# Rounded rows and remainders stacked 32 partitions apart, one product for two

### What is the reference?

```python
xn = layernorm(x)
x = x + gnn0(xn, edges) + mix0(xn)            # 3 diffusion steps; linear attention
x = x + ffn0(layernorm(x))                    # 16 experts, 2 chosen
xn = layernorm(x)
x = x + gat1(xn, edges) + mix1(xn)            # two graph attention layers; linear attention
x = x + moe1(layernorm(x))                    # 8 experts, 2 chosen

def _gat_conv(x, src, dst, W, a_s, a_d, b, concat):
    h = (x @ W).reshape(n, H, C)
    alpha_s = einsum('nhc,hc->nh', h, a_s)
    alpha_d = einsum('nhc,hc->nh', h, a_d)
    logits = leaky_relu(alpha_s[src] + alpha_d[dst], 0.2)
    alpha = _segment_softmax(logits, dst, n)
    out = segment_sum(h[src] * alpha[:, :, None], dst, num_segments=n)
    ...

def _moe(x, Wr, br, W1, b1, W2, b2):
    ...
    h = gelu(einsum('ecd,edf->ecf', expert_in, W1) + b1[:, None, :])
    expert_out = einsum('ecf,efd->ecd', h, W2) + b2[:, None, :]
    contrib = expert_out[where(keep, slot, 0)]
    y = zeros((N, d)).at[tok].add(contrib * w_norm[:, None])
```

### Which lines change?

The rounded rows stand on partitions 0 and up of one tensor, their remainders on partitions 32 and up; the selectors are written at both places; the rows between are zero. One product over 32 + k partitions replaces the two over k. For the last bias, the gates' rounded rows are copied a second time to partition 64 and up, and the bias stands there as rounded, rounded, remainder, so that one product replaces three.

```diff
-        b_down_hi = sb("b_down_hi", [EXPERTS[1], D], f32r)
-        b_down_lo = sb("b_down_lo", [EXPERTS[1], D], f32r)
+        LOW = 32
+        b_down = sb("b_down", [2 * LOW + EXPERTS[1], D], f32r)
-        pick = sb("pick", [2 * H, 2 * H, P], f32r)
-        spread = sb("spread", [EXPERTS[0], 8, 2, FF], f32r)
+        pick = sb("pick", [LOW + 2 * H, 2 * H, P], f32r)
+        spread = sb("spread", [LOW + EXPERTS[0], 8, 2, FF], f32r)
...
+        stacked = sb("stacked", [2 * LOW + EXPERTS[1], 2, N], f32r)
+        alT, mT, gateT = stacked[:, 1, :], stacked[:, 0, :], stacked[:, 1, :]
...
# GpSimd, at the start, ahead of the first `consts`
+            then(nc.gpsimd.memset(stacked[:, :, :].bitcast(f32), 0.0))
+            then(nc.gpsimd.memset(b_down[:, :].bitcast(f32), 0.0))
             nc.gpsimd.memset(ctxbd[:, :, :], 0.0).then_inc(consts, 1)
...
             then(nc.gpsimd.memset(spread[:, :, :, :].bitcast(f32), 0.0))
-            fill(spread[:, :, :, :], 0, [[-2, 8], [-1, 2], [0, FF]], 1)
+            for p in (0, LOW):
+                fill(spread[p:p + EXPERTS[0], :, :, :], 0, [[-2, 8], [-1, 2], [0, FF]], 1)
             then(nc.gpsimd.memset(pick[:, :, :].bitcast(f32), 0.0))
-            nc.gpsimd.affine_select(out=pick[:, :, :], ...
+            fill(pick[0:2 * H, :, :], 0, [[-1, 2 * H], [0, P]], 1)
+            low = pick[LOW:LOW + 2 * H, :, :]
+            nc.gpsimd.affine_select(out=low, ...
                 .then_inc(selectors_ready, 1)
...
# ScalarE, the gates
+                if L:
+                    act.wait_ge(gateT_rounded, L + 1)
+                    copy(gateT[2 * LOW:2 * LOW + EXPERTS[1], :], gateT[0:EXPERTS[1], :].bitcast(f32))\
+                        .then_inc(gate_copied, 1)
...
# VectorE: the bias of the last layer (the remainders of the rows go to partition 32 and up likewise)
-            go(V.tensor_copy(b_down_hi[:, :], b_down1))
+            go(V.tensor_copy(b_down[0:EL, :], b_down1))
+            V.tensor_copy(b_down[LOW:LOW + EL, :], b_down1).then_inc(b_down_ready, 1)
             settle()
-            V.tensor_tensor(b_down_lo[:, :], b_down1, b_down_hi[:, :].bitcast(f32), ALU.subtract)\
+            V.tensor_tensor(b_down[2 * LOW:2 * LOW + EL, :], b_down1, b_down[0:EL, :].bitcast(f32), ALU.subtract)\
...
# TensorE
-            def selected(dst, selector, rows_hi, rows_lo):
+            def selected(dst, selector, rows):
-                mm(dst, selector, rows_hi, start=True, stop=False)
-                return mm(dst, selector, rows_lo, start=False, stop=True)
+                return mm(dst, selector, rows, start=True, stop=True)
...
-                    mm(dst, alT_hi[0:k, cols], pick[0:k, 0:k, 0], start=True, stop=False)
-                    ins = mm(dst, alT_lo[0:k, cols], pick[0:k, 0:k, 0], start=False, stop=True)
+                    ins = mm(dst, alT[0:LOW + k, cols], pick[0:LOW + k, 0:k, 0], start=True, stop=True)
...
+            pe.wait_ge(gate_copied, 1)
             for t in range(T):
                 dst = bank[3 + t][:, :]
                 cols = slice(t * P, (t + 1) * P)
-                g_hi, g_lo = gateT_hi[0:EXPERTS[1], cols], gateT_lo[0:EXPERTS[1], cols]
-                mm(dst, g_hi, b_down_hi[:, :], start=False, stop=False)
-                mm(dst, g_hi, b_down_lo[:, :], start=False, stop=False)
-                mm(dst, g_lo, b_down_hi[:, :], start=False, stop=False)
+                mm(dst, gateT[:, cols], b_down[:, :], start=False, stop=False)
```

More of the change, by code:

```diff
@@ L250, in gps_two_layers @@
         waT_full, waT_ready = sem("waT_full"), sem("waT_ready")
+        gate_copied = sem("gate_copied")
         w_high, w_low, v_low = sem("w_high"), sem("w_low"), sem("v_low")
@@ L356, in _ @@
             then(nc.gpsimd.memset(spread[:, :, :, :].bitcast(f32), 0.0))
-            fill(spread[:, :, :, :], 0, [[-2, 8], [-1, 2], [0, FF]], 1)
+            for p in (0, LOW):
+                fill(spread[p:p + EXPERTS[0], :, :, :], 0, [[-2, 8], [-1, 2], [0, FF]], 1)
             then(nc.gpsimd.memset(pick[:, :, :].bitcast(f32), 0.0))
-            nc.gpsimd.affine_select(out=pick[:, :, :], in_=pick[:, :, :].bitcast(f32), compare_op=ALU.not_equal,
+            fill(pick[0:2 * H, :, :], 0, [[-1, 2 * H], [0, P]], 1)
+            low = pick[LOW:LOW + 2 * H, :, :]
+            nc.gpsimd.affine_select(out=low, in_=low.bitcast(f32), compare_op=ALU.not_equal,
                                     fill=1.0, base=0, pattern=[[-1, 2 * H], [0, P]], channel_multiplier=1)\
@@ L441, in gateT_part @@
                 act.wait_ge(gateT_full, L + 1)
-                copy(gateT_hi[0:EXPERTS[L], :], bank[b][0:EXPERTS[L], 0:N]).then_inc(gateT_rounded, 1)
+                copy(gateT[0:EXPERTS[L], :], bank[b][0:EXPERTS[L], 0:N]).then_inc(gateT_rounded, 1)
+                if L:
+                    act.wait_ge(gateT_rounded, L + 1)
+                    copy(gateT[2 * LOW:2 * LOW + EXPERTS[1], :], gateT[0:EXPERTS[1], :].bitcast(f32))\
+                        .then_inc(gate_copied, 1)
             def steps_part(j0, j1):
@@ L503, in alT_part @@
                 act.wait_ge(alT_full, g + 1)
-                copy(alT_hi[0:k, :], bank[b][0:k, 0:N]).then_inc(alT_rounded, 1)
+                copy(alT[0:k, :], bank[b][0:k, 0:N]).then_inc(alT_rounded, 1)
             def exp_weights(j):
@@ L545, in _ @@
             act.wait_ge(mT_full, 1)
-            copy(mT_hi[:, :], bank[2][0:2 * H, 0:N]).then_inc(mT_rounded, 1)
+            copy(mT[0:2 * H, :], bank[2][0:2 * H, 0:N]).then_inc(mT_rounded, 1)
             for c in range(C):
@@ L593, in _ @@
             act.wait_ge(mT_full, 2)
-            copy(mT_hi[0:1, :], bank[6][0:1, 0:N]).then_inc(mT_rounded, 1)
+            copy(mT[0:1, :], bank[6][0:1, 0:N]).then_inc(mT_rounded, 1)
             for s in range(T):
@@ L826, in gateT_part @@
                 dve.wait_ge(gateT_rounded, L + 1)
-                V.tensor_tensor(gateT_lo[0:E, :], bank[b][0:E, 0:N], gateT_hi[0:E, :].bitcast(f32), ALU.subtract)\
+                V.tensor_tensor(gateT[LOW:LOW + E, :], bank[b][0:E, 0:N], gateT[0:E, :].bitcast(f32), ALU.subtract)\
                     .then_inc(gateT_ready, 1)
@@ L884, in _ @@
             dve.wait_ge(b_down_in, 16)
-            go(V.tensor_copy(b_down_hi[:, :], b_down1))
+            EL = EXPERTS[1]
+            go(V.tensor_copy(b_down[0:EL, :], b_down1))
+            V.tensor_copy(b_down[LOW:LOW + EL, :], b_down1).then_inc(b_down_ready, 1)
             settle()
-            V.tensor_tensor(b_down_lo[:, :], b_down1, b_down_hi[:, :].bitcast(f32), ALU.subtract)\
+            V.tensor_tensor(b_down[2 * LOW:2 * LOW + EL, :], b_down1, b_down[0:EL, :].bitcast(f32), ALU.subtract)\
                 .then_inc(b_down_ready, 1)
@@ L961, in _ @@
                                        walk_hi[:, t, :].bitcast(f32), ALU.mult, ALU.subtract).then_inc(walk_ready, 1)
-            dve.wait_ge(b_down_ready, 1)
+            dve.wait_ge(b_down_ready, 2)
             for t in range(T):
@@ L1050, in alT_part @@
                 dve.wait_ge(alT_rounded, g + 1)
-                V.tensor_tensor(alT_lo[0:k, :], bank[b][0:k, 0:N], alT_hi[0:k, :].bitcast(f32), ALU.subtract)\
+                V.tensor_tensor(alT[LOW:LOW + k, :], bank[b][0:k, 0:N], alT[0:k, :].bitcast(f32), ALU.subtract)\
                     .then_inc(alT_ready, 1)
@@ L1102, in _ @@
             dve.wait_ge(mT_rounded, 1)
-            V.tensor_tensor(mT_lo[:, :], bank[2][0:2 * H, 0:N], mT_hi[:, :].bitcast(f32), ALU.subtract)\
+            V.tensor_tensor(mT[LOW:LOW + 2 * H, :], bank[2][0:2 * H, 0:N], mT[0:2 * H, :].bitcast(f32), ALU.subtract)\
                 .then_inc(mT_ready, 1)
@@ L1187, in _ @@
             dve.wait_ge(mT_rounded, 2)
-            V.tensor_tensor(mT_lo[0:1, :], bank[6][0:1, 0:N], mT_hi[0:1, :].bitcast(f32), ALU.subtract)\
+            V.tensor_tensor(mT[LOW:LOW + 1, :], bank[6][0:1, 0:N], mT[0:1, :].bitcast(f32), ALU.subtract)\
                 .then_inc(mT_ready, 1)
@@ L1375, in gate_spread @@
                 for m in range(len(banks) * 2):
-                    ins = selected(half(banks[m // 2], m % 2), spread[0:E, m, :, :].rearrange("p a f -> p (a f)"),
-                                   gateT_hi[0:E, :], gateT_lo[0:E, :])
+                    ins = selected(half(banks[m // 2], m % 2),
+                                   spread[0:LOW + E, m, :, :].rearrange("p a f -> p (a f)"), gateT[0:LOW + E, :])
                     if m % 2:
@@ L1565, in _, with broadcast @@
             PAIR = (0, 1, 6, 7)
-            def broadcast(b, row, rows_hi, rows_lo, full):
+            def broadcast(b, row, rows, full):
                 for h in range(2):
-                    ins = selected(half(b, h), pick[:, row + h, :], rows_hi, rows_lo)
+                    ins = selected(half(b, h), pick[:, row + h, :], rows[0:LOW + 2 * H, :])
                 ins.then_inc(full, 1)
@@ L1575, in _ @@
             for j in range(2):
-                broadcast(PAIR[j], 2 * j, alT_hi, alT_lo, src_full)
```

(16 more changed lines are left out.)

### What does the profiler show before the change?

How to read it: one execution, slowest core, us unless ns; L and a number is a source line. 1 busy time by engine, 2 the same in 40 slices (tenths; PEclk the granted TensorE clock), 3 DMA queues, 4 the chain that set the end, 5 groups by cost and what they waited for, 6 DMA issues and landing times.

```text
span 206.8 us, 2816 instructions
## 1 busy us (share of the span) xinstructions
PE 200.2 (97%) x949; PEld 136.0 (66%) x949; DVE 141.2 (68%) x431; ACT 69.4 (34%) x163; POOL 31.2 (15%) x44
## 2 busy tenths in 40 slices
PE   6999999999999999999999999999989999999993
PEld 4786455676642889854476687889874464688641
DVE  3899799999866521469353949996954688946302
ACT  2538384224120211171211079950454122113200
POOL 3300020000134074000135056000300011110000
PEclk9999999999999889999999999999999999999999
DMA  5999899985033600046000000000029000000002
GB/s 171 329 408 360 171 407 414 409 355 172 38 78 128 204 0 0 0 166 240 3 0 0 2 3 0 0 0 3 0 62 340 4 0 3 2 0 0 0 0 101
DMA packets 8956, 23.64 MB, mean 114 GB/s; under 512 B 2408, under 2 KB 2408, under 8 KB 8944
## 3 DMA queue, kind: packets, MB, share of 16 engines
q1 hardware_dynamic: 8656, 23.42, 31.5%
q10 hardware_dynamic: 288, 0.07, 0.1%
HBM read 22.95 MB, written 0.52 MB: 114 GB/s over the span
## 4 chain that ended last, share of the span: by engine, by line
PE 92%; DVE 5%; POOL 1%; issue 1%; ACT 0%; POOLq 0%
PE bank L1268 14%; PE bank L1294 12%; PE bank L1386 11%; PE bank L1398 8%; PE bank L1305 7%; PE bank L1343 7%; PE bank L1441 4%; PE bank L1456 3%; PE bank L1349 3%; PE bank L1410 3%; PE bank L1282 2%; PE bank L1412 2%; PE bank L1411 2%; PE bank L1350 2%; PE bank L1520 2%; PE bank L1334 2%
## 5 line engine op out<-in xcount | busy, mean ns | idle before, releaser
L1294 PE MATMUL bank<-raw,xT 128*128 128x512 f32 x56 | 25.0, 594 | 0.0
L1386 PE MATMUL bank<-xT,raw 128*128 128x256 f32 x96 | 24.3, 406 | 0.0
L1398 PE MATMUL bank<-raw,ring 128*128 128x512 f32 x48 | 21.4, 594 | 0.0
L1386 PEld LDWEIGHTS bank<-xT,raw 128*128 128x128 f32 x96 | 18.8, 202 | 2.9
L332 POOL TENSOR_TENSOR rstd<-veps,minus_half 128x1 f32<-128x1 f32 x12 | 7.9, 659 | 79.5 <-DVE veps L635 56.5
L1294 PEld LDWEIGHTS bank<-raw,xT 128*128 128x128 f32 x56 | 10.2, 190 | 11.2 <-issue 11.0
L871 DVE TENSOR_SCALAR ring<-iota_bf,edges,radix 128x128 bf16<-128x128 bf16 x64 | 17.3, 305 | 0.0
L1398 PEld LDWEIGHTS bank<-raw,ring 128*128 128x128 f32 x48 | 8.9, 190 | 10.0 <-issue 9.9
L1305 PE MATMUL bank<-xT,raw 128*128 128x256 f32 x64 | 15.1, 386 | 0.2 <-DVE xT L666 0.2
L1343 PE MATMUL bank<-raw,yT 128*128 128x512 f32 x32 | 14.5, 594 | 0.0
L449 ACT ACTIVATE ring<-iota_bf,turn 128x256 bf16<-128x256 bf16 x32 | 13.2, 498 | 2.7 <-PE bank L1456 2.7
(11 more groups left out here) (286 smaller groups left out, 386.4 us busy)
## 6 DMA issues: line engine op xcount, KB each, us to landing
raw<-in_up SPq DMA_DIRECT2D x6, 512.0 KB, 8.9
raw<-in_down SPq DMA_DIRECT2D x6, 512.0 KB, 13.0
raw<-in_k SPq DMA_DIRECT2D x4, 512.0 KB, 5.8
raw<-in_q SPq DMA_DIRECT2D x4, 512.0 KB, 6.6
raw<-in_v SPq DMA_DIRECT2D x4, 512.0 KB, 7.5
raw<-in_out SPq DMA_DIRECT2D x4, 512.0 KB, 5.2
raw<-in_gat SPq DMA_DIRECT2D x4, 512.0 KB, 9.9
raw<-in_gnn SPq DMA_DIRECT2D x2, 512.0 KB, 10.5
```

The lines of the kernel that those rows point to most:

```text
L1294: ins = mm(bank[banks[t]][:, :], xT_at(c, t), w.at(c), start=c == 0, stop=c == C - 1)
L1386: ins = mm(half(m // 2, m % 2), w.at(c, m * P, (m + 1) * P), xT_at(c), start=c == 0, stop=c == C - 1)
L1398: ins = mm(dst, hid[:, m, cols], w.at(m), start=m == 0 and not opened, stop=m == k - 1)
```

### How long did it take before?

| | before |
|---|---|
| time, median of 3 runs (lowest, highest) | 209.26 us (208.55, 209.73) |
| the profiled execution's own time | 209.69 us |
| its span in the trace | 206.8 us |
| instructions | 2816 |
| TensorE matmul busy | 200.2 us (97%), 949 matmuls |
| VectorE busy | 141.2 us (68%) |
| ScalarE busy | 69.4 us (34%) |
| GpSimd busy | 31.2 us (15%) |
| mean granted TensorE clock | 0.992 of full |
| chain that ended last | TensorE 92%, VectorE 5%, GpSimd 1%, issue 1% |

### What was predicted before the run?

TensorE was taken to bound the kernel nearly everywhere the change acts. Savings of 4.7, 0.9 and about 0.4 us made 6.0 us; with 0.9 us given back for waiting, the forecast was 204.2 us, likely 203.0 to 206.4 us.

### Did it help?

Faster: a run takes 3.0% less time than it did.

| | before | after |
|---|---|---|
| time, median (lowest, highest) | 208.91 us (207.45, 209.73), 4 runs | 202.53 us (201.59, 203.53), 4 runs |
| the profiled execution's own time | 209.69 us | 201.59 us |
| its span | 206.8 us | 199.6 us |
| TensorE matmuls, busy | 949, 200.2 us | 902, 192.8 us |
| VectorE, GpSimd busy | 141.2, 31.2 us | 141.4, 35.3 us |

The ratio is 0.970, with a 95% interval of 0.966 to 0.975: 3% faster. The time lies 0.5 us under the stated range.

What follows compares the result with a forecast made beforehand.

Steps and rivals of the forecast that it cites:

- the stated range: Whole kernel's time: likely between 203.0 and 206.4 us, around a forecast of 204.2 us.
- 0.9 us given back for waiting beside a busy ScalarE and VectorE: Logits and weights, 121 to 131 us: some of 1.9 us saved becomes TensorE waiting; 0.9 us deducted over the whole kernel.
- the bias: Last bias: 4 of 6 products taken away at 0.23 us each, 0.9 us saved.
- 39 spreading products at 0.12 us, 4 of the bias at 0.23 us, 0.4 us for narrow ones, 6.0 us in all: TensorE's chain: products taken away save 4.7, 0.9 and about 0.4 us, deeper ones costing the same; 6.0 us before deduction.
- The added work lies beside the path: GpSimd's selectors end at about 83.1 us, before TensorE asks at 85.0 us; added memsets and copies fall while TensorE is busy.
- The strongest way to no gain: Products or selector writes at partitions 32 and up run slower; doubled product length and selectors 2 us late give about 210.5 us.

### Why was the prediction right in its direction and wrong in its size?

The main cause of the measured gain is what was forecast: TensorE bounds the kernel, one product replaces two at the same pace whether it covers 16 or 48 partitions, and nearly every product taken away comes off the end. The size was missed, 202.53 us against 204.2 us forecast, by three terms: 0.9 us given back for waiting beside a busy ScalarE and VectorE, where none came in the stretch named and some 0.4 us elsewhere; the bias, worth 1.32 us and not 0.9; and 0.8 us outside the traced span, which the forecast put at nothing. With the spreading products issued twice at their new place and depth, the kernel took 206.5 us instead of 201.8 us in executions of equal clock; with the bias back at three shallow products per tile it took 203.1 to 203.3 us. That is 4.7 and 1.3 to 1.5 us of the 6.4 us between the medians of before (208.91 us) and after. Added up along TensorE's list, from the chains of the two profiles, the products taken away give 4.52 us and 1.32 us, 5.84 us.

Point by point:

- "39 spreading products at 0.12 us, 4 of the bias at 0.23 us, 0.4 us for narrow ones, 6.0 us in all": right in kind. The sum of the two chains is 5.84 us, 4.52 us of it from the spreads (5.1 forecast before the deduction) and 1.32 us from the bias (0.9 forecast).
- The bias is the term that was sized too small. Only the pace of the products was counted. The row read was one product of 0.23 us out of the middle of the group. It doesn't show that the first of the group took 0.43 us and the large products behind it 3.64 instead of 3.45 us. With 72 partitions both surcharges vanish: with three products of 8 partitions per tile the stretch from the first bias product to the last large one took 5.24 us, with three of 72 partitions, same number and pace, 4.84 us.
- "Some of the 1.9 us between 121 and 131 us turns into waiting, 0.9 us are given back": this step failed. In that stretch 16 products fewer brought 1.89 us, all of it, though ScalarE is busy for 10 us of 10. A busy neighbour is not a limit by itself: TensorE has no wait for ScalarE there, and only one of 0.3 us for VectorE, which it had before too. What did fall short lies elsewhere and is smaller. Between 87 and 122 us 8 spreading and 2 narrow products fewer should have given 1.15 us and gave 0.90, and in the second attention layer 0.55 us were due and 0.36 came; both times TensorE reached the transposes of VectorE's maxima before they were there. The remaining 0.1 us is rounding: a spreading product takes 0.117 us, not 0.12.
- "The added work lies beside the path": it held in the profiled execution, but without the margin. The selectors end at 83.71 us, not at 83.1, and TensorE asks at 83.7, not at 85.0 us, since this execution had the full clock from 66 to 78 us. It did not hold with the dip: in the kernel with the doubled products, which writes its selectors as the kernel after does, GpSimd's work held up the gates on VectorE. The 32 products began at 69.91 us and the spreads at 85.70 us there, against 69.87 and 85.08 us before: 0.6 us. The kernel after has no trace with the dip.
- The strongest way to no gain, deeper products running slower, didn't happen: a median of 277 ns each over 48 partitions against 276 over 16.
- About 0.8 us are no part of the forecast's argument at all. The kernel before takes a median of 2.8 us outside its traced span, the kernel after 2.0 us in all of its executions. The kernel with the doubled products, which has as many instructions as before (2817 against 2816), mostly takes 2.1 us, so it isn't the number of instructions; what it is, no run shows.

The sum of it: 5.84 us along TensorE's list instead of the 5.1 us forecast; 0.8 us outside the span; 0.4 us the other way, since at equal clock the spans differ by 5.4 us and not by 5.84; and 0.35 us because the median of before came down from 209.26 to 208.91 us with one more run. 204.2 - 0.75 - 0.8 + 0.4 - 0.35 is 202.7 us, against 202.53 measured. The 0.4 us are located in part: with the dip, the 0.6 us at the gates are of that size. Without it, the kernel after begins its 32 products 0.4 to 0.6 us later than before did in its one trace, which has the dip; whether before begins later too without it, no trace shows.

The Trainium skill's page "TensorEngine Tiling (Array Packing)" says, under Key Properties, that a change of tiling mode drains TensorE, that is, makes it finish what it has in work. The traces fit that: 0.2 us going from 128-partition products to those of 8 or 48, and 0.2 us back, and neither at 72. Whether the products of few partitions run in a tiling mode of their own, no trace shows.

### What carries over to other kernels?

Two small accumulating products over few partitions cost as much as two full ones (0.12 us for 256 columns, 0.23 us for 512); put their operands in one tensor at partition 0 and 32, zeros between, and one product does both. When sizing such a change, read the group of products with its neighbours on both sides, not one product out of its middle: here 0.4 of the bias's 1.32 us of gain stood in the first row of the group and in the row behind it. And before giving back part of a sum to a busy neighbour, find the wait that would carry it: where the profile shows no wait of the bounding engine for that neighbour, the saving may come through in full, and it is the next change that meets the limit, as happened when all spreads were run over 72 partitions: 0.9 us faster, where 3 to 4.4 us were expected. Look at added work in executions of both clocks, too: it was free in one and cost about 0.6 us in the other.

### What did the runs show of the hardware that was not expected?

- Depth classes. Products of 8, 34, 40 and 48 partitions between 128-deep ones cost 0.2 us on entry and 0.2 us on exit; products of 72 don't. Between 48 and 72 no run tells where the border lies.
- VectorE held by GpSimd. Small VectorE operations with two inputs in SBUF took 1.13 to 1.87 us instead of 0.17 to 0.2 when they began beside a GpSimd select or addition, and ended with it. The timeline of the kernel with all spreads over 72 partitions shows it at the selectors too:

```profile
79.82 2.00 POOL L319 TENSOR_SCALAR_AFFINE_SELECT pick<-pick 16x2048 fp32r<-16x2048 f32 x1
80.71 1.15 DVE L811 SCALAR_TENSOR_TENSOR kept<-poss,mask 128x32 f32<-128x32 f32 x1
...
81.96 2.02 POOL L363 TENSOR_SCALAR_AFFINE_SELECT pick<-pick 16x2048 fp32r<-16x2048 f32 x1
82.15 1.87 DVE L830 TENSOR_TENSOR gate<-kept 128x32 f32<-128x32 f32 x1
84.08 0.10 PEld L1377 LDWEIGHTS bank<-ident,gate 128*16 128x16 f32 x2 [0.77 <-DVE gate L830]
```

In the profiled execution of the kernel after the same two operations began during GpSimd's memset (77.63 to 79.43 us), and were not held:

```profile
78.81 0.19 DVE L810 SCALAR_TENSOR_TENSOR kept<-poss,mask 128x32 f32<-128x32 f32 x1
79.30 0.19 DVE L829 TENSOR_TENSOR gate<-kept 128x32 f32<-128x32 f32 x1
```

The Trainium skill's page "SBUF — State Buffer", under Who interferes with whom, says that a VectorE instruction with two SBUF inputs contends with a GpSimd instruction that reads SBUF and not with one that only writes it. The traces agree on both halves: held beside the selects and the addition, not beside the memset. The change moved the selects to where the gates are computed when the clock dips just ahead of them. In the kernel with the doubled products at such a clock the two operations took 1.13 and 1.87 us, TensorE waited 0.4 us for the gates, and the spreads began 0.6 us late.

- The clock. Some executions are granted a mean of 0.88 of the full clock over 14 us from 66 us on (a mean that lies between its levels of 1.2 and 2.4 GHz), others 1.00, with TensorE equally busy ahead of it: 8.69 against 7.00 us for the same 32 products. Two single profiles can differ by that much with no cause in the kernel. The eight kept traces differ at their start as well: the first 30 products take 5.31 to 5.71 us in the four with the dip and 6.04 to 6.26 us in the four without, at a granted clock of 1.00 in all. What links the two, no run shows.
